# Summing key features on VectorE instead of TensorE in a linear-attention layer

### What does this kernel compute?

```python
u = layernorm(x)
q, k, v = u @ wq.T, u @ wk.T, u @ wv.T              # 16 heads of 64
qf = exp(q_head @ rf.T / 8 - norm(q_head))          # 64 features
kf = exp(k_head @ rf.T / 8 - norm(k_head))
kv = kf.T @ v                                       # per head, summed over tokens
norm_ = qf @ kf.sum(over tokens)                    # the sum that the change moves
x = x + ((qf @ kv) / (norm_ + 1e-6)) @ w_out.T + b_out
x = x + relu(layernorm(x) @ W1 + b1) @ W2 + b2
```

### Which lines change?

The features of each tile are added on VectorE into `k_acc` (f32, 128 x 1024, tokens still apart in the partitions). After the last tile VectorE splits it into a rounded bf16 part and a bf16 remainder, and TensorE sums both over the partitions with the column of ones, once, in the fourth group of the query stage. The casts into `s_cols` read PSUM, and move from the second to the sixth group. Both `kp` buffers and the load of W1 over them now also wait for the adds.

```diff
@@ TensorE
-            def kvks(g, b):
+            def kvsum(g):
                 t.wait_ge(a_kp, g + 1)
                 t.wait_ge(a_v, 2 * g + 2)
...
                 ins.then_inc(p_kv, 1)
-                take(b)
+
+            def ksprod():
+                take(4)
+                t.wait_ge(d_hl, 2)
                 for p in range(8):
-                    ins = t.matmul(bank(b)[:, p:p + 1], kp[g % 2][:, p * 128:(p + 1) * 128], onec[:, 0:1],
-                                   start=True, stop=True)
+                    for i in range(2):
+                        ins = t.matmul(bank(4)[:, p:p + 1], khl[i][:, p * 128:(p + 1) * 128], onec[:, 0:1],
+                                       start=i == 0, stop=i == 1)
                 ins.then_inc(p_ks, 1)
-                free[b] = [(d_ss, g + 1)]
+                free[4] = [(d_sc, 4)]
...
                     projk(g)
                     if g > 0:
-                        kvks(g - 1, 1)
+                        kvsum(g - 1)
...
                     if c == 0:
+                        if j == 3:
+                            ksprod()
                         if j == 1:
-                            kvks(NT - 1, 4)
+                            kvsum(NT - 1)
@@ GpSimd
-            g.wait_ge(p_ks, 16)
+            g.wait_ge(p_kv, 16)
+            g.wait_ge(d_acc, 16)
@@ ScalarE
                     if g >= 2:
-                        s.wait_ge(p_ks, g - 1)
+                        s.wait_ge(p_kv, g - 1)
+                        s.wait_ge(d_acc, g - 1)
@@ VectorE
-            def ksum(g, b):
-                v.wait_ge(p_ks, g + 1)
-                if g > 0:
-                    v.wait_ge(d_ss, g)
-                v.tensor_add(ssb[:], ssb[:], bank(b)[:, 0:8]).then_inc(d_ss, 1)
+            def featsum(g):
+                v.wait_ge(a_kp, g + 1)
+                if g == 0:
+                    v.tensor_copy(kacc[:], kp[0][:]).then_inc(d_acc, 1)
+                else:
+                    v.wait_ge(d_acc, g)
+                    v.tensor_add(kacc[:], kacc[:], kp[g % 2][:]).then_inc(d_acc, 1)
...
-                    if g > 0:
-                        ksum(g - 1, 1)
                     if g == 0:
                         v.wait_ge(m_bo, 16)
                     v.tensor_add(xt(g), xt(g), bias[:]).then_inc(d_b1, 1)
+                    if g > 0:
+                        featsum(g - 1)
...
             def qstage(c):
                 if c == 0:
+                    featsum(NT - 1)
+                    v.wait_ge(d_acc, NT)
+                    v.tensor_copy(khl[0][:], kacc[:]).then_inc(d_hl, 1)
+                    v.wait_ge(d_hl, 1)
+                    v.tensor_sub(khl[1][:], kacc[:], khl[0][:]).then_inc(d_hl, 1)
 
                     v.wait_ge(p_v, 2 * NT)
                     v.memset(kvb[:], 0.0).then_inc(d_kz, 1)
...
-                            ksum(NT - 1, 4)
-                            v.wait_ge(d_ss, NT)
+                        if j == 5:
+                            v.wait_ge(p_ks, 1)
...
-                                    src = ssb[lo:lo + 64, :].rearrange("p (i a) -> p i a", a=2)[:, :, a:a + 1]
+                                    src = bank(4)[lo:lo + 64, 0:8].rearrange("p (i a) -> p i a", a=2)[:, :, a:a + 1]
```

More of the change, by code:

```diff
@@ L63, in build_nc @@
         expfb = sbuf("expf_bf", [128, 1024], BF16)
-        ssb = sbuf("s_sb", [128, 8], F32)
         bnst = [sbuf(f"bnst{i}", [128, 12], F32) for i in range(2)]
@@ L99, in build_nc @@
         ubx = [sbuf(f"ubx{i}", [128, 1024], BF16, esx) for i in range(2)]
+        esx.close()
+        esx = ExitStack()
+        sbuf("wk_half", [128, 4096], BF16, esx)
+        kacc = sbuf("k_acc", [128, 1024], F32, esx)
+        khl = [sbuf(f"k_acc{i}", [128, 1024], BF16, esx) for i in range(2)]
         esx.close()
@@ L161, in build_nc @@
         d_wz = sem("dve_warm")
-        d_init, d_bn, d_mv, d_u, d_sk, d_kpre, d_ss, d_kz, d_kvb, d_sc, d_sq, d_rD, d_qs, d_m, d_x, d_o = [
-            sem("dve_" + n) for n in ("init", "bn", "mv", "u", "sqk", "kpre", "ksum", "kvzero", "kvb", "scols",
+        d_init, d_bn, d_mv, d_u, d_sk, d_kpre, d_acc, d_hl, d_kz, d_kvb, d_sc, d_sq, d_rD, d_qs, d_m, d_x, d_o = [
+            sem("dve_" + n) for n in ("init", "bn", "mv", "u", "sqk", "kpre", "kacc", "kacc_parts", "kvzero", "kvb", "scols",
                                       "sqq", "rD", "qs", "m", "x", "o")]
         d_b1, d_b2 = sem("dve_bout"), sem("dve_b2")
-        N_INIT = 4
+        N_INIT = 3
         def kn(c, j, half=0):
@@ L979, in dve_prog @@
             v.memset(onec[:], 1.0).then_inc(d_init, 1)
-            v.memset(ssb[:], 0.0).then_inc(d_init, 1)
             stats(0)
```

### What does the profiler show before the change?

The page is one execution under the profiler, slowest core; times in us unless marked ns, Lnnn a source line. Parts: engine busy times, 40 slices in busy tenths (PEclk is TensorE's granted clock), DMA queues, the critical chain, the costliest instruction groups (busy, mean ns, idle before and its releaser), DMA issues.

```text
span 741.6 us, 10572 instructions; the slowest of 8 cores (739.9 to 741.6 us)
## 1 busy us (share of the span) xinstructions
PE 730.4 (98%) x3976; PEld 347.5 (47%) x3976; DVE 281.5 (38%) x402; ACT 208.9 (28%) x335; POOL 18.8 (3%) x38
## 2 busy tenths in 40 slices
PE   8989999999999999999999999999999999999998
PEld 3475555554444444444444444444444444444443
DVE  5386155564585866353013913013013013013013
ACT  3466344457444433210310310310310310310310
POOL 3010000000000000000000000000000000000000
PEclk9999999999999999999999999999999999999999
DMA  8993301726020337029433600042700000013014
GB/s 206 218 253 58 58 2 27 119 56 114 1 41 17 58 49 123 1 57 143 84 58 57 114 0 1 1 68 46 114 1 1 0 1 1 0 57 156 15 57 171
DMA packets 27168, 48.29 MB, mean 65 GB/s; under 512 B 18544, under 2 KB 18672, under 8 KB 24304
## 3 DMA queue, kind: packets, MB, share of 16 engines
q0 software_dynamic: 4896, 25.51, 21.2%
q1 hardware_dynamic: 22080, 22.04, 10.1%
q10 hardware_dynamic: 144, 0.07, 0.1%
HBM read 60.54 MB, written 8.39 MB: 93 GB/s over the span
## 4 chain that ended last, share of the span: by engine, by line
PE 95%; DVE 2%; issue 1%; DMA 1%; ACT 1%; DVEq 0%; ACTq 0%
PE P L523 30%; PE P L543 30%; PE P L464 8%; PE P L328 7%; PE P L476 7%; PE P L302 6%; PE P L342 1%; PE P L353 1%; PE P L438 1%; DMA xr<-x 1%; PE P L399 1%; DVE bnst L782 1%; PE T L280 1%; PE P L288 1%; DVE ub L796 0%
## 5 line engine op out<-in xcount | busy, mean ns | idle before, releaser
L974 DVE TENSOR_TENSOR xr<-xr,P 128x1024 f32<-128x1024 f32 x63 | 76.9, 1221 | 312.2 <-PE P L543 312.2
L523 PE MATMUL P<-uT,w_a 128*128 128x512 bf16 x512 | 112.3, 379 | 0.0
L523 PE MATMUL P<-uT,wo_bf 128*128 128x512 bf16 x512 | 111.2, 379 | 0.0
L730 ACT ACTIVATE h_odd<-P,b_sb 128x1024 bf16<-128x1024 f32 x32 | 35.7, 1115 | 182.4 <-PE P L523 182.4
L730 ACT ACTIVATE wq_bf<-P,b_sb 128x1024 bf16<-128x1024 f32 x32 | 35.6, 1114 | 158.2 <-PE P L523 158.2
L523 PEld LDWEIGHTS P<-uT,wo_bf 128*128 128x128 bf16 x512 | 50.0, 98 | 60.5
L523 PEld LDWEIGHTS P<-uT,w_a 128*128 128x128 bf16 x512 | 50.0, 98 | 60.4
L476 PE MATMUL P<-uT,wq_bf 128*128 128x512 bf16 x256 | 60.0, 379 | 0.0
L302 PE MATMUL P<-uT,wk_bf 128*128 128x512 bf16 (+1 forms) x320 | 58.3, 336 | 0.9 <-ACT k L601 0.7
L464 PE MATMUL P<-wo_bf,qp 128*128 128x512 bf16 x256 | 57.4, 379 | 0.4 <-issue 0.3
L328 PE MATMUL P<-wv_bf,uT 128*128 128x512 bf16 x256 | 57.8, 379 | 0.0
(11 more groups left out here) (85 smaller groups left out, 520.0 us busy)
## 6 DMA issues: line engine op xcount, KB each, us to landing
xr<-x SPq DMA_DIRECT2D x16, 512.0 KB, 9.6
w_a<-w POOLq DMA_DIRECT2D x8, 1024.0 KB, 13.2
out<-xr SPq DMA_DIRECT2D x15, 512.0 KB, 2.6
wo_bf<-w POOLq DMA_DIRECT2D x4, 1024.0 KB, 13.5
w_c<-w POOLq DMA_DIRECT2D x4, 1024.0 KB, 16.5
wk_bf<-wk POOLq DMA_DIRECT2D x8, 256.0 KB, 13.1
wv_bf<-wv POOLq DMA_DIRECT2D x2, 1024.0 KB, 14.4
wq_bf<-wq POOLq DMA_DIRECT2D x2, 1024.0 KB, 9.2
```

Source lines behind the costliest of these rows:

```text
L523: ins = t.matmul(bank(lo + r), w[:, (ic % 4) * 1024 + dc * 128:(ic % 4) * 1024 + (dc + 1) * 128], uT[:, ch * 4096 + dc * 512:ch * 4096 + ( ...
L730: s.activation(out=h[blk % 2][:, ic * 1024:(ic + 1) * 1024], in_=PP[(ic + 1) % 2][:], func=AF.Relu, bias=b1s[:, i:i + 1]).then_inc(a_h, 1)
L974: v.tensor_add(xt(g), xt(g), PP[lo // 2][:]).then_inc(d_o, 1)
```

### How fast was the old version?

| | before |
|---|---|
| median of 3 runs | 743.22 us (743.21 to 743.53) |
| profiled execution | 743.45 us, span of the slowest core 741.6 us |
| TensorE busy | 730.4 us (98%) |
| VectorE busy | 281.5 us (38%) |
| ScalarE busy | 208.9 us (28%) |
| granted TensorE clock | full in every slice |
| share of PE in the chain that ended last | 95% |
| products with the column of ones | 128, 5.5 us busy in all |

### What was expected?

The prediction took TensorE to bound the feature stage. A saving of 3.2 us less 0.4, 1.7 and 0.5 us left 0.6 us of gain; it took 742.4 us, range 740.9 to 743.6 us.

### Did it help?

About level: a run takes 0.36% more time than it did.

The changed kernel takes 746.24 us (median of 5 runs, 745.66 to 746.54), the kernel before 743.45 us (743.21 to 743.67). The ratio is 1.0036, 95% interval 1.0022 to 1.0051: slower, by 2.8 us. The profiled execution took 745.66 us, with a span of 743.6 us on the slowest core.

What follows compares the result with a forecast made beforehand.

Steps and rivals of the forecast that it cites:

- the price of the turn: At the turn to the query stage and after: 0.4 us final sum, 1.7 us wait, 0.5 us late casts, 2.6 us together.
- One-column products leave TensorE: 3.2 us: Feature stage: eight one-column products per tile go, 0.20 us per tile, 3.2 us saved over sixteen tiles.
- The adds fit into VectorE's idle time in the tiles: Feature stage: one 128x1024 add per tile, about 1.2 us, fits VectorE, which waits 2.12 us in each tile.
- TensorE waits 1.7 us for the third query copy: Turn to query stage: about 4.2 us of VectorE work delays clearing, KV copy and third query copy; TensorE waits 1.7 us.
- The final sum costs 0.4 us: Query stage: sixteen one-column products of the new final sum, 25 ns each, take back 0.4 us on TensorE.
- The late `s_cols` casts cost 0.5 us: Later in the query stage: four casts (0.94 us) ahead of the third wo x KV copy delay TensorE about 0.5 us.
- The strongest way to slower: Adds with one bf16 operand take nearly 2 us, VectorE's chain at the turn grows 2 us or more: 745.0 us.

### Why was the prediction wrong?

The prediction expected 742.4 us (740.9 to 743.6; 743.22 less its sum of 0.6 us of gain is 742.6), with a chance of 0.63 for no difference above 0.2%; the kernel took 746.24 us, 2.8 us more than before. The main cause of the slowdown is that at the turn to the query stage VectorE does two adds, a copy and a subtraction of 128x1024 before it clears `KV_bf` and `s_cols`. ScalarE's copy of KV waits 4.05 us for that, TensorE waits 2.1 us for the query copy behind it, and on many cores TensorE's clock then falls to half. Three measured times show it. With the clearing alone moved ahead of the last add, the copy and the subtraction, the changed kernel took 743.50 us. With the same work in an order that keeps the clearing, the KV copy and the bank copies ahead, it took 741.01 us, against 743.21 us before. And with only idle VectorE work of the same size put at that place in the kernel before, that kernel took 747.74 us.

The step that failed is the price of the turn. The prediction had the right path, but took 2.6 us for the final sum, the wait and the late casts where the traces show 3.9 us, and it put the loss of TensorE's clock behind the wait at nothing, without a reason.

- *One-column products leave TensorE: 3.2 us.* Right. On every core the feature stage fell by 2.9 to 3.3 us (72.9 to 73.2 before, 69.9 to 70.0 after), and the last tile's, in the query stage, gave 0.2 us more. Their modelled length, 0.34 us for eight, would have promised 5.5 us; the distance to the next start, 0.20 us, was the right measure.
- *The adds fit into VectorE's idle time in the tiles.* Right: 1.22 us each, and 0.85 us of idle time is left per tile.
- *TensorE waits 1.7 us for the third query copy.* The mechanism was right, link by link; the size was short. By the prediction's own terms the copy lands at 170.0 and not 169.9, which makes the wait 1.8 us. From the start of the third query group to the projection behind it 3.98 us pass instead of 1.73: 2.25 us. VectorE's new work was taken as 4.2 us; its operations came to 4.5 us (2.55, 0.69 and 1.22), and with the gaps between them 4.7 us pass from the bias add's end at 159.85 to the clearing's start at 164.59.
- *The final sum costs 0.4 us.* It cost twice that. The sixteen products start about 26 ns apart, as expected, but the product with `wo` behind them starts 0.87 us after the first of them, and 0.32 us of that is idle time for which the profile shows no releaser. With this burst one group later, where TensorE ran without a wait, it was 0.70 us.
- *The late `s_cols` casts cost 0.5 us.* Short too: the product with `wo` in the seventh query group waits 0.60 us for VectorE's copy, and starts 0.99 us behind the projection before it instead of 0.21, so 0.78 us. The time to spare was half of what was taken: the copy had ended 0.62 us before the product (175.33 to 175.95), and in the changed kernel, where the product waits for it, 0.36 us pass between the two (177.58 to 177.94), which leaves 0.26 us.
- *These terms, re-measured on a core at full clock*: -3.0 in the feature stage and, in the query stage, -0.2 + 2.25 + 0.87 + 0.78 = +3.7. That is 0.7 us slower, as the cores that kept their clock show (261.2 to 261.5 us from the first key product to the feed-forward part, 260.5 before). The sum's sign was thus already wrong before the clock.
- *The missing term: the clock.* The prediction counted TensorE's wait by its own length. On four of the eight profiled cores the granted clock fell to 0.50 (1.2 GHz) for some 3 us behind the wait, and those cores took 262.4 to 262.9 us: 0.9 to 1.7 us more than the others. Over the five runs 29 of 40 cores show the mean clock of 0.998 or 0.997 that goes with it. The time is that of the slowest core, and in each of the five runs the slowest core is one of these. The Trainium skill, "TensorE: Matmul & The Clock Gate", Part 1, says that a monitor of TensorE's activity halves the array's clock when the engine has been idle. By that rule, the trace agrees that the clock is halved behind a wait; but the page asks for a longer idle time than the 2.1 us that came before the fall here, and the measurement decides. Why four cores lost the clock after that wait and four did not, no run shows.
- *The strongest way to slower* was named as adds of nearly 2 us and 2 us or more of extra VectorE work at the turn. The adds took 1.22 us and that work was 0.5 us longer than counted, so that way was not taken. The chance of 0.06 for slower was far too small, because 0.6 us of gain was left between a saving read exactly and three costs that were each estimated without margin.

The profiled cores account for 0.7 us at full clock and up to 2.4 us at the lowered one. The medians differ by 2.8 us, and the spans of all cores tell where the rest comes from. Their mean is 742.4 us over the five runs, and 740.4 us over 15 runs of the kernel before: 2.0 us more. The slowest core of a run lies 1.7 us above that mean, where it lay 0.9 us above it before, and this adds 0.8 us.

### What carries over to other kernels?

When work moves from the bounding engine to one with idle time, that idle time must be looked up at the turns between stages too, where other engines wait for what this engine does next. Here the clearing of two buffers, worth 1.2 us itself, stood behind 4.8 us of new work that nobody needed yet. Put what another engine waits for first, and give new work the place with the latest need; that order alone made 746.24 us into 741.01 us. And a wait like the 2.1 us here is to be priced above its length, since half of the profiled cores lost the full clock behind it.

### What did the runs show of the hardware?

- Behind a wait of TensorE of 2.1 us (changed kernel) or 1.8 us (the kernel before with idle VectorE work at the turn) in an otherwise full stage, the clock fell on some cores and not on others in the same execution: 4 of 8 and 3 of 8. It cost 0.9 to 1.8 us. With a wait of 1.4 us, in the changed kernel with the clearing moved ahead, none of the eight profiled cores lost the clock there, and over its ten runs two of 80 cores show a mean clock as low as one that did (0.997).
- A group of eight 512-column products took 2.91 or 3.51 us where the clock was low, instead of 1.89 us at full clock.
- One-column products start 25 to 26 ns apart, each with its own weight load, while the profile gives each a length of 163 ns. The Trainium skill, "TensorE: Matmul & The Clock Gate", Part 1, states a floor of about 25 ns between starts; the trace agrees.
- An f32 add of 128x1024 with one bf16 operand took VectorE 1.22 us, as long as the one with two f32 operands (1.22 us).
